# Clearing a spare table behind each early gather, and moving ten gathers behind the first stores

## The chip, the cores and the metric

The kernel runs on one core of a Trainium2 chip. The time is that of the device in microseconds; the kernel before took 567.21 us (median of three runs, 566.86 to 568.72). The core has five engines with a queue of instructions each: TensorE (PE; its weight loads are listed as PEld), VectorE (DVE), ScalarE (ACT), GpSimd (POOL) and SyncE (SP), which only issues transfers here. They wait for one another by semaphores. The gathers and scatters by a list of row numbers (indirect DMAs) are issued by GpSimd, which writes their descriptors.

## The reference

The input `x` is 32 signals of 120000 samples, cut into 938 frames of 128 (30016 rows in all). What is computed is

```
h = dct(frames)                                  # 128-point, orthonormal
h = h + lru(layernorm(h))                        # a complex diagonal recurrence along the frames, by FFT
y = layernorm(h)                                 # all 30016 rows
probs = softmax(y @ Wr, axis=0)                  # over the rows, for each of 8 experts
vals, idx = top_k(probs.T, 1024)                 # each expert takes its 1024 best rows
out_e = gelu(y[idx] @ W1 + b1) @ W2 + b2         # 128 -> 512 -> 128
out = h + sum over experts of vals * out_e, added at the rows idx
```

A row may be taken by several experts, so the answers of the experts are added to the output rows.

## The kernel before, in words

The first half of the time (to some 290 us) makes `h`, stores it to `out`, copies `out` to a second DRAM tensor `kept` (L636), and computes the logits into `far`. Then VectorE, ScalarE and TensorE find each expert's cutoff by counting (to 340 us), and turn it into row numbers: `extract`, `choose` and `number` (L1612, L1656, L1665) on VectorE with `ranks` and `place` on TensorE fill `index`, 128 rows by 64 columns, one column for each tile of 128 rows: expert e has the eight columns 8e to 8e+7. `number` signals `index_ready` for each half of an expert.

What follows is the expert stage. GpSimd gathers rows from `kept` into `found`, one indirect DMA for each column (`find`, L1884 to L1891), 64 in all. For each expert VectorE takes the moments of the gathered rows (`moments_of_found`, L1671, waits for the expert's eight gathers by `found_in`) and their scores (`score_of_found`, L1708), ScalarE normalises the rows (L841), TensorE transposes them (L1155), multiplies up (L1172) and, behind ScalarE's Gelu (L860), down (L1183), and VectorE writes bias and weight into `adds` (`answer`, L1724 to L1744) and signals `adds_ready` for each half of an expert. GpSimd scatters `adds` to `out` (`add`, L1893 to L1906), eight indirect DMAs for each expert. Expert 0's are plain stores of `found` plus the answer (L1906); those of the experts behind it add to what lies in DRAM (L1903). As experts share rows, the adds of an expert wait until all those of the expert ahead have landed (`added`, L1896).

The order on GpSimd's queue is written out by hand at the end (L1909 to L1919): first `FOUND_FIRST` gathers, then expert by expert its eight stores, with `FOUND_BETWEEN` gathers behind each until all 64 are issued. Before, these are 54 and 2, so two gathers stand in each of the five gaps behind experts 0 to 4, and none in the last two. VectorE's order of experts is at L1747 to L1800; it takes the moments of expert 7 between the answers of experts 5 and 6.

`e2` (L260) is 128 partitions by 2 x 128 f32. It holds the ends of the recurrence's blocks in the first half of the kernel and is not used in the expert stage.

Of the kernel before, what the change touches and what calls it, by code (L numbers as in the profile page):

```python
# [57 lines left out]
PAIRS = E // 2  # L58
BOUND_MARGIN, BOUND_FLOOR = 1.01**2, 1e-12
NEAREST_OF_BOUND = 0.98 * (1 - 1 / 1.01)  # L60
FOUND_FIRST = 54
WEIGHED_AFTER = {3: (3, 5), 5: (5, 7), 6: (7, 8)}
FOUND_BETWEEN = 2
COPIED_ROWS = 512
RING, SLOTS = 8, 4
TURN = RING * SLOTS
# [139 lines left out]
def build(nc, x, nu, theta, gamma_r, gamma_i, Wr, W1, b1, W2, b2, out):  # L206
# [13 lines left out]
    with ExitStack() as ctx:  # L220
        def sb(name, shape, dt=F32):
            return ctx.enter_context(nc.sbuf_tensor(name, shape, dt))
# [37 lines left out]
        e2 = sb("e2", [P, 2, COLS])  # L260
# [89 lines left out]
        def sem(name):  # L350
            return ctx.enter_context(nc.semaphore(name))
# [106 lines left out]
        down_copied = sem("down_copied")  # L458
        adds_ready = sem("adds_ready")
        added = sem("added")  # L460
        kept_in = sem("kept_in")

        e_moved = [sem(f"e_moved{group}") for group in range(3)]
# [1339 lines left out]
        def _(pool):  # L1803
# [80 lines left out]
            def find(n):  # L1884

                e, m = n // SLOT_TILES, n % SLOT_TILES
                if m % 4 == 0:
                    pool.wait_ge(index_ready, 2 * e + m // 4 + 1)
                pool.indirect_dma_start(found[:, n, :], None, kept,  # L1889
                                        bass.IndirectOffsetOnAxis(ap=index[:, n:n + 1], axis=0)  # L1890
                                        ).then_inc(found_in[e], 16)  # L1891

            def add(e):  # L1893

                if e:
                    pool.wait_ge(added, 128 * e)  # L1896
                for m in range(SLOT_TILES):
                    if m % 4 == 0:
                        pool.wait_ge(adds_ready, 2 * e + m // 4 + 1)
                    n = e * SLOT_TILES + m  # L1900
                    at_rows = bass.IndirectOffsetOnAxis(ap=index[:, n:n + 1], axis=0)
                    if e:
                        pool.indirect_dma_start(rows, at_rows, adds[:, n, :], None, compute_op=ALU.add  # L1903
                                                ).then_inc(added, 16)
                    else:
                        pool.indirect_dma_start(rows, at_rows, adds[:, n, :], None).then_inc(added, 16)  # L1906


            pool.wait_ge(kept_in, 16)  # L1909
            for n in range(FOUND_FIRST):  # L1910
                find(n)
            n = FOUND_FIRST
            for e in range(E):
                add(e)
                for _ in range(FOUND_BETWEEN):
                    if n < E * SLOT_TILES:
# [25 lines left out]
```

## Time and profile before

| what | value |
|---|---|
| median of three runs | 567.21 us (566.86 to 568.72) |
| the profiled execution | 567.38 us, span 565.6 us |
| PE, PEld busy | 416.6 us (74%), 324.7 us (57%) |
| DVE, ACT busy | 400.9 us (71%), 292.0 us (52%) |
| POOL busy | 300.7 us (53%), 213 instructions |
| gathers (L1889) | 64, 67.6 us busy, mean 1056 ns |
| plain stores (L1906) | 8, 7.8 us busy, mean 975 ns |
| adding stores (L1903) | 56, 88.7 us busy, mean 1583 ns |

The span is the time from the first to the last instruction of the profiled execution; its device time is a little longer. An instruction's row gives its start in us from the start of the span and its duration. For an indirect DMA on GpSimd the duration is the time in which GpSimd is at work on it, not that in which the data move; a reader finds the landing in who waited for it. In brackets stands how long the engine sat idle ahead of the instruction and what ended this; "issue" is an idle time for which the profile shows no wait.

### The profile page before, as it was taken

Reading aid. Unit: us, or ns where it says so; the run is one execution under the profiler, and the core shown is the slowest. Engines: PE = TensorE matmul, PEld = TensorE weight load, DVE = VectorE, ACT = ScalarE, POOL = GpSimd, SP = SyncE. Lnnn points to the kernel's source line nnn. Section 1 sums busy time; section 2 is a strip of 40 time slices with the busy share of each in tenths; the row PEclk is TensorE's granted clock in tenths of the full one; section 3 lists DMA queues with packets and bytes.
Section 4 is the critical chain, followed back from the end, with each engine's and each line's share of the span. In section 5 each row is a group of like instructions: output and inputs, shape, how many; then the busy total and the mean of one; then the engine's idle time right before and its main releaser. Section 6 shows DMA issues by size and latency. Waiting matters only on the chain.

```text
span 565.6 us, 12071 instructions
## 1 busy us (share of the span) xinstructions
PE 416.6 (74%) x4013; PEld 324.7 (57%) x4013; DVE 400.9 (71%) x1582; ACT 292.0 (52%) x560; POOL 300.7 (53%) x213
## 2 busy tenths in 40 slices
PE   6888879899888888889832334415899899994900
PEld 5777879866777778876521221102377666773700
DVE  4887979699568869789967657898856698616200
ACT  3787950047678973017766650006387778664400
POOL 0477750027668871005800001777777888888773
PEclk9999999999899999999955555555699999997965
DMA  8789706599877912669989990111232344443332
GB/s 174 141 198 280 170 13 133 129 195 257 235 154 153 161 29 68 140 193 286 261 258 340 341 327 17 42 47 46 52 91 87 38 74 77 75 71 37 32 31 20
DMA packets 86116, 77.44 MB, mean 137 GB/s; under 512 B 15022, under 2 KB 82930, under 8 KB 85810
## 3 DMA queue, kind: packets, MB, share of 16 engines
q1 hardware_dynamic: 68674, 64.52, 44.1%
q0 software_dynamic: 10368, 8.40, 10.3%
q10 hardware_dynamic: 7024, 3.89, 3.0%
q8 instruction: 27, 0.44, 0.3%
q14 instruction: 23, 0.19, 0.1%
HBM read 52.27 MB, written 39.39 MB: 162 GB/s over the span
## 4 chain that ended last, share of the span: by engine, by line
PE 34%; DVE 22%; POOL 13%; DMA 11%; issue 9%; ACT 7%; SPq 1%; ACTq 1%; DVEq 0%; POOLq 0%
POOL out L1903 11%; PE banks L1015 8%; PE banks L1042 5%; PE banks L941 5%; DMA xin<-in_x 4%; PE banks L1052 3%; ACT xn L692 3%; PE banks L1085 3%; DMA out<-hid,index 3%; PE banks L927 2%; DMA ring<-toeplitz 2%; PE banks L1183 2%; DVE xn L1563 2%; DVE hid L1714 2%; PE banks L1172 2%
## 5 line engine op out<-in xcount | busy, mean ns | idle before, releaser
L1263 DVE BATCH_NORM_STATS2 stats<-hid 120x6 f32<-120x128 f32 (+1 forms) x512 | 104.9, 278 | 17.5 <-ACT hid L683 17.0
L1889 POOL DMA_INDIRECT hid<-kept,index x64 | 67.6, 1056 | 88.3 <-DVE index L1668 69.5
L1903 POOL DMA_INDIRECT out<-hid,index x56 | 88.7, 1583 | 20.9 <-issue 14.9
L941 PE MATMUL banks<-const,xt 128*120 128x128 f32 x512 | 73.1, 287 | 11.1 <-ACT xt L678 10.7
L787 ACT ACTIVATE xt<-banks 128x480 f32<-128x480 f32 x64 | 36.3, 571 | 86.7 <-PE banks L1042 85.5
L941 PEld LDWEIGHTS banks<-const,xt 128*120 128x120 f32 x512 | 62.7, 189 | 19.8 <-ACT xt L678 13.7
L1811 POOL TENSOR_TENSOR small<-small,powers 120x16 f32<-120x16 f32 (+2 forms) x18 | 47.9, 2663 | 45.1 <-DVE small L1281 45.1
L1879 POOL TENSOR_TENSOR small<-small,powers 120x16 f32<-120x16 f32 x15 | 43.2, 2901 | 42.6 <-DVE small L1281 37.3
L1015 PE MATMUL banks<-xn,ring 122*120 122x128 f32 x512 | 59.0, 276 | 7.9 <-issue 3.4
L1015 PEld LDWEIGHTS banks<-xn,ring 122*120 122x120 f32 x512 | 57.6, 189 | 9.2 <-issue 8.4
L1172 PE MATMUL banks<-xt,w_ring 128*128 128x512 f32 x128 | 61.3, 615 | 0.0
L1183 PEld LDWEIGHTS banks<-w_ring,xn 128*128 128x128 f32 x512 | 59.8, 194 | 2.5 <-issue 2.4
L1183 PE MATMUL banks<-w_ring,xn 128*128 128x128 f32 x512 | 60.6, 278 | 0.0
L860 ACT ACTIVATE xn<-banks,b_cols 128x512 f32<-128x512 f32 x64 | 43.6, 687 | 30.7 <-PE banks L1172 28.3
L1464 DVE TENSOR_TENSOR hid<-hid,banks 120x512 f32 (+1 forms) x64 | 42.5, 685 | 13.3 <-PE banks L1015 12.7
L683 ACT ACTIVATE hid<-banks 120x512 f32<-120x512 f32 (+1 forms) x64 | 37.8, 591 | 10.0 <-PE banks L941 10.0
L678 ACT ACTIVATE xt<-banks 128x480 f32<-128x480 f32 x64 | 37.5, 588 | 10.3 <-PE banks L927 10.3
L927 PE MATMUL banks<-const,xin 120*128 120x120 f32 x256 | 37.8, 277 | 5.7 <-DMA xin<-in_x 5.7
L1042 PE MATMUL banks<-const,hid 120*128 120x120 f32 x256 | 39.2, 277 | 1.9 <-DVE hid L1464 1.0
L692 ACT ACTIVATE xn<-hid,small 120x128 f32<-120x128 f32 (+1 forms) x80 | 39.6, 596 | 1.8 <-DVE small L1382 1.8
L1172 PEld LDWEIGHTS banks<-xt,w_ring 128*128 128x128 f32 x128 | 23.2, 196 | 25.9 <-issue 20.2
L811 ACT ACTIVATE xn<-xn,trial 128x1920 uint16<-128x1920 uint16 x13 | 24.6, 1896 | 19.8 <-DVE trial L1576 16.1
(222 smaller groups left out, 687.8 us busy)
## 6 DMA issues: line engine op xcount, KB each, us to landing
kept<-out SPq DMA_DIRECT2D x1, 15008.0 KB, 51.1
xin<-in_x SPq DMA_DIRECT2D x28, 480.0 KB, 6.9
out<-hid SPq DMA_DIRECT2D x14, 960.0 KB, 11.0
w_ring<-in_L_ffn_W SPq DMA_DIRECT2D x16, 256.0 KB, 3.3
ring<-toeplitz SPq DMA_DIRECT2D x32, 112.5 KB
toeplitz<-ring SPq DMA_DIRECT2D x6, 545.0 KB, 11.1
out<-hid SPq DMA_DIRECT2D x2, 784.0 KB
xin<-in_x SPq DMA_DIRECT2D x4, 384.0 KB
```

Source lines behind the costliest of these rows:

```text
L692: ins = act.activation(xn[0:L, :, bass.ds(c * HB + b, 1)].rearrange("p k a -> p (k a)"), hid[:, bass.ds(c * HB + b, 1), :].rearrange("p a ...
L860: act.activation(acts[:, g, f], banks[:, 1 + f, :], ACT.Gelu, bias=b1_cols[:, FC * e + f:FC * e + f + 1]).then_inc(gelu_ready, 1)
L927: mm = pe.transpose(spread_rows[:, a, f], xin[:, n // 4, 2 * (n % 4) + a, f * D:(f + 1) * D], cut["identity"][0:L, 0:L].rearrange("p (q j) ...
L941: mm = pe.matmul(banks[0:L, 2 + n % 4, i * D:(i + 1) * D], xt[:, n % 2, i, :], cut["basis_t"], start=True, stop=True)
L1015: mm = pe.matmul(banks[0:L, 2 + n % 4, q * COLS:(q + 1) * COLS], lags[:, slot, (4 * (n % 2) + q) // WOVEN, 0:L, (4 * (n % 2) + q) % WOVEN] ...
L1042: mm = pe.transpose(banks[:, n % 2, j * L:(j + 1) * L], hid[:, c * HB + 4 * j + n, :], cut["identity"][0:L, 0:L])
L1172: pe.matmul(banks[:, 1 + f, :], w1_ring[:, e % 2, f * P:(f + 1) * P], xt_all[:, g], start=True, stop=True).then_inc(up_ready, 1)
L1183: mm = pe.matmul(banks[:, 5 + g, m * D:(m + 1) * D], acts[:, g, f, m * P:(m + 1) * P], w2_ring[:, e % 2, f, :], start=f == 0, stop=f == FC ...
L1263: ins = dve.bn_stats(stats[:, slot, b, :], hid[:, bass.ds(c * HB + b, 1), :].rearrange("p a k -> p (a k)"))
L1811: pool.tensor_tensor(small[:, slot, 4, columns], small[:, slot, 2, columns], powers[0:L, columns], ALU.pow).then_inc(done, 1)
L1889: pool.indirect_dma_start(found[:, n, :], None, kept, bass.IndirectOffsetOnAxis(ap=index[:, n:n + 1], axis=0)).then_inc(found_in[e], 16)
L1903: pool.indirect_dma_start(rows, at_rows, adds[:, n, :], None, compute_op=ALU.add).then_inc(added, 16)
```

## The change

Behind each of the gathers in front of the first store GpSimd clears `e2` with a memset. Each of these memsets but the first waits for the one ahead of it, by a new semaphore `paced`. `FOUND_FIRST` is 44 in place of 54, `FOUND_BETWEEN` 4 in place of 2. The number of gathers and stores and what they move stay as they were.

```diff
-FOUND_FIRST = 54
+FOUND_FIRST = 44
-FOUND_BETWEEN = 2
+FOUND_BETWEEN = 4
...
         added = sem("added")
+        paced = sem("paced")
...
             pool.wait_ge(kept_in, 16)
             for n in range(FOUND_FIRST):
                 find(n)
+                if n:
+                    pool.wait_ge(paced, n)
+                pool.memset(e2[:, :, :], 0.0).then_inc(paced, 1)
             n = FOUND_FIRST
             for e in range(E):
                 add(e)
```

With the new numbers the first 44 gathers are those of experts 0 to 4 and half of expert 5. The gap behind expert 0's stores gathers the rest of expert 5, the next two gaps expert 6, the last two expert 7. The last gather stands, as before, right ahead of expert 5's stores.

## Rows read from the trace of the kernel before

**Rows 1.** The page, part 1: busy time, share of the span, instructions.
```profile
PE 416.6 (74%) x4013; PEld 324.7 (57%) x4013; DVE 400.9 (71%) x1582; ACT 292.0 (52%) x560; POOL 300.7 (53%) x213
```
**Rows 2.** Busy time by stretches; the columns are named in the first line.
```profile
core 0: us, PE busy (x) PEld busy (x) DVE busy (x) ACT busy (x) POOL busy (x), PEclk, DMA share, GB/s
480.00:500.00 20.00, 20.00 (x123) 14.85 (x122) 12.87 (x55) 13.62 (x24) 16.43 (x12) 1.00 0.47 67
```
**Rows 3.** Timeline of GpSimd, store phase: start, duration, what, [idle before, releaser].
```profile
453.12 1.07 POOL L1889 DMA_INDIRECT hid<-kept,index  x1 [0.30 <-issue]
454.49 1.14 POOL L1889 DMA_INDIRECT hid<-kept,index  x1 [0.30 <-issue]
455.93 1.83 POOL L1903 DMA_INDIRECT out<-hid,index  x1 [0.31 <-DMA out<-hid,index]
...
474.08 1.62 POOL L1903 DMA_INDIRECT out<-hid,index  x1 [0.51 <-DMA out<-hid,index]
...
508.53 0.97 POOL L1889 DMA_INDIRECT hid<-kept,index  x1 [0.31 <-issue]
509.81 1.63 POOL L1903 DMA_INDIRECT out<-hid,index  x1 [0.30 <-issue]
...
543.21 1.55 POOL L1903 DMA_INDIRECT out<-hid,index  x1 [1.99 <-DMA out<-hid,index]
...
556.24 1.56 POOL L1903 DMA_INDIRECT out<-hid,index  x1 [0.30 <-issue]
```
**Rows 4.** Timeline of GpSimd, the gathers in front of the first store.
```profile
351.24 1.23 POOL L1889 DMA_INDIRECT hid<-kept,index  x1 [69.16 <-DVE index L1668]
352.78 0.95 POOL L1889 DMA_INDIRECT hid<-kept,index  x1 [0.30 <-issue]
...
355.29 2.69 POOL L1889 DMA_INDIRECT hid<-kept,index  x1 [0.30 <-issue]
...
362.43 0.94 POOL L1889 DMA_INDIRECT hid<-kept,index  x1 [0.30 <-issue]
...
424.93 1.00 POOL L1906 DMA_INDIRECT out<-hid,index  x1 [0.30 <-issue]
```
**Rows 5.** GpSimd by lines, 351 to 425 us: count, busy us, mean ns, idle before.
```profile
L1889 POOL DMA_INDIRECT hid<-kept,index x54 | 57.2, 1060 | 85.3 <-DVE index L1668 69.5 <-issue 15.8
```
**Rows 6.** Memsets of GpSimd: one group by lines, two in the timeline.
```profile
L1806 POOL MEMSET far<- 128x22 f32 x2 | 0.2, 118 | 0.0
...
217.14 0.90 POOL L1861 MEMSET xin<- 128x960 f16 x1 [3.53 <-DMA e<-xin]
218.10 0.13 POOL L1863 MEMSET xin<- 128x8 f16 x1
```
**Rows 7.** Timeline of VectorE in the front.
```profile
355.07 2.16 DVE L1624 TENSOR_TENSOR_SCAN xn<-xin,xn 128x960 f16<-128x960 f16 x1
...
367.22 1.63 DVE L1676 BATCH_NORM_STATS2 xn<-hid 128x6 f32<-128x128 f32 x8
...
400.19 0.57 DVE L1662 TENSOR_SCALAR xin<-xin,const 122x512 f16<-122x512 f16 x1
...
416.26 1.14 DVE L1742 SCALAR_TENSOR_TENSOR hid<-hid,setup 128x128 f32<-128x128 f32 x4
...
419.05 1.14 DVE L1742 SCALAR_TENSOR_TENSOR hid<-hid,setup 128x128 f32<-128x128 f32 x4
```
**Rows 8.** Timeline of VectorE: expert 7's moments and its last answer.
```profile
511.13 1.64 DVE L1676 BATCH_NORM_STATS2 xn<-hid 128x6 f32<-128x128 f32 x8 [11.24 <-DMA hid<-kept,index]
...
538.82 0.69 DVE L1738 TENSOR_TENSOR hid<-hid,setup 128x512 f32<-128x512 f32 x1
```
**Rows 9.** VectorE by lines, 351 to 425 us.
```profile
L1662 DVE TENSOR_SCALAR xin<-xin,const 122x512 f16<-122x512 f16 x13 | 6.1, 469 | 0.5
L1608 DVE TENSOR_SCALAR ring<-setup,bounds 128x1024 f16<-128x1024 f16 x12 | 5.0, 481 | 0.0
```
**Rows 10.** Timeline of TensorE: four transposes behind the pause, four later.
```profile
517.85 1.11 PE L1155 MATMUL banks<-const,xn 128*128 128x128 f32 x4 [8.31 <-ACT xn L841]
...
525.79 0.60 PE L1155 MATMUL banks<-const,xn 128*128 128x128 f32 x4
```

## What the change is predicted to do

> **What bounds the kernel now.** I read the page first: over the whole span TensorE is busiest (74%) and GpSimd busy for 53% [rows 1]. That share misleads, so I went to the busy time by stretches of 20 us: from 440 us on GpSimd is busy for some 16.5 of 20 us, and what it does there is nothing but indirect DMAs [rows 2]. The timeline of GpSimd shows what fills the other 3.5 us. Each indirect DMA is followed by 0.30 us in which GpSimd waits for nothing that is shown; a gather takes about 1.35 us from start to start there, an adding store 1.86 us (1.56 + 0.30) [rows 3]. Real waits are rare: 0.21 us over the usual gap at 474 us and the same again at 491 us, then 2.0 us twice, ahead of the last two blocks, where no gather stands between the adds [rows 3]. The front, from the first gather at 351.24 us to the first store at 424.93 us, is as dense: 54 gathers, the usual one 0.94 us + 0.30 us gap, with a few long ones (2.69 us at 355.29) [rows 4, 5]. So from 351 us to 557.8 us GpSimd is one chain in which every microsecond put in comes out at the end, unless it falls into one of the short waits. What the others need lies ahead of it: the first expert's rows are ready to store at 420.19 us (419.05 + 1.14), GpSimd comes to them at 424.93 [rows 4, 7].
>
> **The sum, part by part.** The profiled execution took 567.38 us, 1.8 us more than its span, and lies 0.2 us over the median of 567.21; the sum is made on 567.38.
>
> *The clears.* 44 memsets of 128x256 f32 enter GpSimd's own stream, one behind each of the first 44 gathers. The trace has no memset of this size and none behind a gather. Its memsets fit a line: 118 ns for 22 elements, 0.90 us for 960, so 0.83 ns an element, and 256 elements give 118 + 234 x 0.83 = 312 ns [rows 6]. From the end of the 960-element one (217.14 + 0.90) to the start of the next there are 0.06 us [rows 6]. So 0.31 to 0.37 us each if the 0.30 us gap stays with the gather beside it. From below: the gap of 0.30 us is as long as the memset, and if GpSimd's data path is free in it, the memset costs nothing. From above: the memset gets a gap of its own like a gather's, 0.37 + 0.30 = 0.67 us. I take 0.37, the nearest row with its short gap, as the gap of 0.30 appears behind DMAs only. 44 x 0.37 = 16.3 us; ends 0 and 29.5 us.
>
> *The wait.* Each memset but the first waits for the one ahead of it. Behind it on GpSimd's queue stands the next gather, and for that all the rest. The memset waited for lies a whole gather back, done some 1.2 us before, so I cost the wait at nothing. If it did cost a semaphore's way through, that is inside the upper end above.
>
> *The front.* Before: 73.7 us for 54 gathers. 57.2 us of that is busy [rows 5]; 54 x 0.94 is 50.8, so 6.4 us are stalls. After: 44 x (0.94 + 0.31) = 55.0, the same 6.4 us of stalls (what causes them comes ahead of 394 us, and stays in the front), and 16.3: 77.7 us. The first store starts at 351.24 + 77.7 = 428.9 us, 4.0 us later.
>
> *The ten gathers moved behind stores.* Twenty are left for the five gaps, four for two in each. A pair costs 2.81 us at 453.12 to 455.93 and 2.61 us at the last gap (both at most 1.4 each) [rows 3]; ten more at 1.35 are 13.5 us, all on the chain. They swallow the waits for the adds' landing that exist in those gaps, twice 0.2 us: -0.4. The two waits of 2.0 us lie in gaps that get no gathers, and stay.
>
> *VectorE against the memset.* The long gather starts at 355.29 inside a scan of VectorE that ends at 357.23, and ends 0.75 us behind it, three such in all; and a tensor-scalar of VectorE at 400.19 takes 0.57 us, beside the other of its line in a mean of 0.47 [rows 4, 7, 9]. Each engine delays the other at times. I add 0.5 us for memsets held back, between 0 and 3 (half of the gathers' 6.4).
> The Trainium skill says (SBUF - State Buffer, Who interferes with whom) that a VectorE instruction with two SBUF inputs holds back only GpSimd work that reads SBUF, and that two-port modes hold back any. By that rule the scans delay gathers, which read their index, and not memsets, and the half microsecond is for the tensor-scalars alone; the long gather agrees with it, no row here shows a memset beside a scan.
>
> *Is anything else late?* The first eight gathers: the eighth starts at 362.43, and a gather lands 2.6 us after its start (508.53 to 511.13), so 365.0; VectorE takes it at 367.22. With 7 x 0.37 = 2.6 us more it lands at 367.6: VectorE loses 0.4 us and has 4.7 + 4.0 to spare before the first store [rows 3, 4, 7, 8]. The last expert's rows: their last gather still stands right ahead of the sixth block of adds, so the path from it through VectorE, ScalarE and TensorE to answers ready at 539.51 (538.82 + 0.69) keeps its 3.7 us ahead of the eighth block at 543.21, and its second half another 7.4 us (four stores) [rows 3, 8]. TensorE will idle up to 17 us longer before it, as the last gather comes so much later, and be colder: behind 8.3 us of idling its first four transposes took 1.11 us, later ones 0.60 [rows 10]. If all its 20 us of work there went at half speed, that would be at most 20 us later against 11 us of room, and 9 us at the end; as rows 10 show it back at 0.60 eight microseconds on, I count 0.
>
> Sum: 4.0 + 13.5 - 0.4 + 0.5 = 17.6 us, on 567.38: **585.0 us** (0.3% of this time, 1.7 us, is what a measurement can tell from no change). With 0.31 for each memset it is 582; with the waits and stalls favourable 580.
>
> **Rivals.**
> *A, the memset falls into the gap.* The 0.30 us is then time in which the next DMA is being prepared and the data path idle. For it: the gap is the same ahead of gathers, stores and behind both. Against it: the gap is never less, as if it belonged to the DMA. The 44 gathers then end at 351.24 + 61.4 = 412.6 us, but the first half of the first expert's rows is ready only at 417.4 (416.26 + 1.14 = 417.40 us, the second half at 420.19 [rows 7]), and GpSimd idles for 4.8 us. So the front gives back 7.5 us at most, against 13.1 for the moved gathers: 567.4 - 7.5 + 13.1 = 573.0 us. Even free memsets make the kernel slower. Half hidden (0.18 us each) the first store comes at 420.5 and the end at 576.
>
> *B, the memset brings its own gap or a change of code.* The first store behind two gathers takes 1.83 us, later ones 1.55 to 1.62 [rows 3]; the first gather after a long pause took 1.23 for 0.95 [rows 4]. With 0.67 us each: 44 x 0.30 = 13.2 more, 598 us.
>
> *C, VectorE is locked out.* The memset holds what VectorE needs while it waits for the gather ahead. 25 tensor-scalars and 3 scans at least lie in the front on VectorE [rows 7, 9]. If each waits half of a 1.62 us period, they lose 28 x 0.81 = 22.7 us; VectorE has 8.7 us to spare before 428.9, so the first store comes 14 us later still: 599 us. It decides from 0.31 us per instruction on. Against it: the delays seen beside gathers are 0.16 us, not 0.8.
> The Trainium skill (GPSIMD Reference, under its section When to use GPSIMD, and Instruction dispatch) says that two of the eight cores make the descriptors and each core begins its share of the next instruction when its own is done; by that six cores would begin the clear during the gather, and with the whole-instruction lock of the SBUF page VectorE would be shut out for most of the period, which is case C. No row here shows a memset behind a gather.
>
> *D, faster.* GpSimd gets in VectorE's way less with a gather every 1.6 us than every 1.25, the first expert's answers come earlier, the memset is hidden as in A, and it takes the stalls of 6.4 us on itself. The time falls below 567.4 only if the first store starts before 424.9 - 13.1 = 411.8 us, 5.6 us ahead of 417.4. Best case: 44 x 1.25 = 55.0 us of front, first store at 406.2, end at 567.4 - 18.7 + 13.1 = 561.8 us. What speaks for it is that stalls on both sides are there; against it, the delays that VectorE shows beside gathers are 0.1 to 0.2 us on some of its instructions, and 5.6 us would need 30 of them.
>
> **Chances.** The sum as forecast 0.62 (its own range 577 to 593); A 0.07 with 0.08 for half hidden; B 0.11; C 0.08; D 0.04. Range 573 to 602: below it lie D and half of A (0.08), above it the worse half of C and of B with a cold TensorE (0.1). Faster by over 0.3% is most of D, 0.03; within 0.3% the rest of D and a little of A, 0.03; slower 0.94.
>
> **What would show it.** In the changed kernel's trace: 44 rows of memset of 0.31 us on GpSimd between gathers, start to start of the gathers 1.62 us in place of 1.25; the first plain store at 429; five gaps with four gathers, each 5.4 us; the last store's start at 573.8 in place of 556.24. Under A the start to start stays 1.25 and the first store waits for VectorE's answers at 417.4. Under B the memset row or the gap on one of its sides is over 0.3 us longer than reckoned. Under C VectorE's tensor-scalars in the front grow from 0.4 us towards 1 us and GpSimd shows a wait for VectorE ahead of the first store. The forecast is wrong if GpSimd's stream has such a wait, or if the rate of the first 44 pairs is off 1.62 us by over 0.2.

## The result, and the profile after

The changed kernel takes 576.49 us (median of 10 runs, 574.58 to 580.99) against 567.56 us for the kernel before in the same rounds (565.95 to 573.42): ratio 1.015, 95% interval 1.011 to 1.019, so slower by 6.3 to 10.7 us, 8.9 by the medians. Forecast were 585.0 us, 17.6 more than the profiled execution. The time lies in the stated range of 573 to 602 us and the kernel did get slower, but the forecast of the size is twice too large. The time is that of "A, half hidden" (576 us), a case to which the prediction gave 0.08.

The two profiled executions are 567.38 and 575.14 us. What the page of the changed kernel says of GpSimd and of the whole (busy us, share, instructions):

```profile
PE 417.3 (73%) x4013; PEld 325.0 (57%) x4013; DVE 402.3 (70%) x1582; ACT 291.8 (51%) x560; POOL 314.4 (55%) x257
```

44 instructions more on GpSimd and 13.7 us more busy; the others as in [rows 1]. The timeline of GpSimd in the changed kernel, the front (start, duration, what, idle before):

```profile
350.87 1.23 POOL L1890 DMA_INDIRECT hid<-kept,index  x1 [69.29 <-DVE index L1669]
352.11 0.32 POOL L1915 MEMSET e<- 128x256 f32 x1
352.60 0.96 POOL L1890 DMA_INDIRECT hid<-kept,index  x1 [0.17 <-issue]
...
355.53 2.29 POOL L1890 DMA_INDIRECT hid<-kept,index  x1 [0.17 <-issue]
...
377.39 1.51 POOL L1890 DMA_INDIRECT hid<-kept,index  x1 [0.17 <-issue]
...
391.24 2.75 POOL L1890 DMA_INDIRECT hid<-kept,index  x1 [0.17 <-issue]
...
416.53 0.95 POOL L1890 DMA_INDIRECT hid<-kept,index  x1 [0.17 <-issue]
417.47 0.33 POOL L1915 MEMSET e<- 128x256 f32 x1
417.97 0.95 POOL L1890 DMA_INDIRECT hid<-kept,index  x1 [0.17 <-issue]
...
419.42 1.01 POOL L1907 DMA_INDIRECT out<-hid,index  x1 [0.17 <-issue]
```

Here is the answer to the main question. The clear's row begins at the moment the gather's row ends (416.53 + 0.95 = 417.48), and 0.17 us stand between it and the next gather. Nothing is left of the 0.30 us of [rows 4] ahead of the clear. From gather to gather it is 0.95 + 0.33 + 0.17 = 1.44 to 1.45 us (416.53 to 417.97), against 1.25 before: a clear costs 0.20 us and not 0.37. The first store starts at 419.42 us where [rows 4] have 424.93.

The store phase of the changed kernel, by the same view:

```profile
450.21 1.02 POOL L1890 DMA_INDIRECT hid<-kept,index  x1 [0.30 <-issue]
451.54 0.98 POOL L1890 DMA_INDIRECT hid<-kept,index  x1 [0.30 <-issue]
452.81 0.94 POOL L1890 DMA_INDIRECT hid<-kept,index  x1 [0.30 <-issue]
454.06 0.95 POOL L1890 DMA_INDIRECT hid<-kept,index  x1 [0.30 <-issue]
455.31 1.80 POOL L1904 DMA_INDIRECT out<-hid,index  x1 [0.30 <-issue]
...
533.36 1.55 POOL L1904 DMA_INDIRECT out<-hid,index  x1 [2.02 <-DMA out<-hid,index]
...
549.96 1.55 POOL L1904 DMA_INDIRECT out<-hid,index  x1 [2.01 <-DMA out<-hid,index]
...
562.98 1.56 POOL L1904 DMA_INDIRECT out<-hid,index  x1 [0.30 <-issue]
```

Four gathers take 5.10 us (450.21 to 455.31). The short waits of [rows 3] for the adds' landing are gone, the two of 2.0 us have stayed. From the first store to the last it is 143.6 us for 131.3 before.

So the 7.7 us between the spans are: the first gather 0.4 us earlier, the front (first gather to first store) 68.6 us for 73.7 (-5.1), the store phase +12.2, and 1.0 more from the last store's start to the end. The front is shorter although it holds 44 clears, since ten gathers have left it. VectorE in the changed kernel's timeline, its three scans first:

```profile
354.90 2.16 DVE L1625 TENSOR_TENSOR_SCAN xn<-xin,xn 128x960 f16<-128x960 f16 x1
...
375.97 2.17 DVE L1625 TENSOR_TENSOR_SCAN xn<-xin,xn 128x960 f16<-128x960 f16 x1
...
391.08 2.16 DVE L1625 TENSOR_TENSOR_SCAN xn<-xin,xn 128x960 f16<-128x960 f16 x1
...
417.20 1.14 DVE L1743 SCALAR_TENSOR_TENSOR hid<-hid,setup 128x128 f32<-128x128 f32 x4
419.98 1.14 DVE L1743 SCALAR_TENSOR_TENSOR hid<-hid,setup 128x128 f32<-128x128 f32 x4
...
517.86 1.65 DVE L1677 BATCH_NORM_STATS2 xn<-hid 128x6 f32<-128x128 f32 x8 [17.35 <-DMA hid<-kept,index]
...
546.57 0.69 DVE L1739 TENSOR_TENSOR hid<-hid,setup 128x512 f32<-128x512 f32 x1
```

and two of its groups by line, 345 to 425 us, before (L1608, L1662) and after (L1609, L1663):

```profile
L1608 DVE TENSOR_SCALAR ring<-setup,bounds 128x1024 f16<-128x1024 f16 x16 | 6.7, 480 | 0.0
L1662 DVE TENSOR_SCALAR xin<-xin,const 122x512 f16<-122x512 f16 x14 | 6.5, 464 | 0.5
```

```profile
L1609 DVE TENSOR_SCALAR ring<-setup,bounds 128x1024 f16<-128x1024 f16 x16 | 7.9, 555 | 0.0
L1663 DVE TENSOR_SCALAR xin<-xin,const 122x512 f16<-122x512 f16 x14 | 6.1, 439 | 0.5
```

The first expert's answers are ready at 418.34 and 421.12 us, 0.9 later than in [rows 7] and 1.3 later when counted from the first gather; GpSimd needs the first at 419.42. So the margin has shrunk from 7.5 to 1.1 us, and there is no wait. The two kinds of tensor-scalar are not locked out: 555 ns for 480, 439 for 464. The longer ones of the first kind add up to 1.2 us, about what VectorE is later.

### The profile page after: what moved, and what is told of

Read it like the earlier page. It is cut to its first block, busy times and chain, and to the rows that moved or that the text cites. A ratio compares the mean times of both kernels' runs of the same rounds, so it can differ in the third digit from the quotient of the medians.

```text
span 573.3 us, 12115 instructions
## 1 busy us (share of the span) xinstructions
PE 417.3 (73%) x4013; PEld 325.0 (57%) x4013; DVE 402.3 (70%) x1582; ACT 291.8 (51%) x560; POOL 314.4 (55%) x257
## 4 chain that ended last, share of the span: by engine, by line
PE 36%; DVE 22%; POOL 10%; DMA 10%; ACT 9%; issue 8%; SPq 1%; ACTq 1%; DVEq 0%; POOLq 0%
POOL out L1904 8%; PE banks L1016 7%; PE banks L1043 5%; PE banks L942 4%; PE banks L1173 4%; PE banks L1184 4%; PE banks L1053 3%; DMA xin<-in_x 3%; ACT xn L693 3%; PE banks L1086 3%; DMA ring<-toeplitz 2%; DVE xn L1564 2%; DVE hid L1715 2%; DVE xn L1625 2%; ACT hid L684 1%
## 5 line engine op out<-in xcount | busy, mean ns | idle before, releaser
L1890 POOL DMA_INDIRECT hid<-kept,index x64 | 65.9, 1029 | 82.5 <-DVE index L1669 69.3
L1728 DVE TENSOR_TENSOR hid<-banks,b_all 128x512 f32<-128x512 f32 x16 | 11.0, 689 | 34.8 <-PE banks L1184 34.7
```

What stands on the lines that cost most here:

```text
L1890: pool.indirect_dma_start(found[:, n, :], None, kept, bass.IndirectOffsetOnAxis(ap=index[:, n:n + 1], axis=0)).then_inc(found_in[e], 16)
```

## The experiments

**The order alone**

```diff
--- before
-FOUND_FIRST = 54
+FOUND_FIRST = 44
...
-FOUND_BETWEEN = 2
+FOUND_BETWEEN = 4
```

> The new order (44 gathers ahead, four in each gap) with no clears. Theory 1 (each clear costs 0.20 us net, and the ten moved gathers are on GpSimd's chain): 44 gathers end at about 412 us, the first store waits for the first expert's answers at 417.4 us, some 5 us of idling, then five gaps 12 to 13 us longer in all; time before + 5 to 6 us. Rival (the moved gathers cost nothing, all of the loss is the clears'): time as before or less.

Measured: 573.76 us against 568.39, ratio 1.0114 (1.0076 to 1.0152), so 4.3 to 8.6 us slower, without a single clear. GpSimd's timeline in this kernel:

```profile
416.53 1.00 POOL L1906 DMA_INDIRECT out<-hid,index  x1 [5.09 <-DVE hid L1742]
...
559.63 1.56 POOL L1903 DMA_INDIRECT out<-hid,index  x1 [0.30 <-issue]
```

GpSimd is through with its gathers 5.1 us too early and stands idle for VectorE; the store phase takes 143.1 us. The front's gain is cut off at 7.5 us, the price in the gaps, 11.8 us, is paid in full. The rival, that all of the loss is the clears', falls.

**The order, halfway**

```diff
--- before
-FOUND_FIRST = 54
+FOUND_FIRST = 49
...
-FOUND_BETWEEN = 2
+FOUND_BETWEEN = 3
```

> Order alone, halfway: 49 gathers ahead and three in each gap, no clears. Theory (a gather costs 1.25 to 1.35 us wherever it stands on GpSimd's chain, and the 5 us that 44 and four lose is the idling for the first expert's answers): the first store at 418.7 us, behind the answers (415 to 418 us), so without idling; 6.2 us less in front, 6 to 6.5 us more in the gaps; time as before within 1 us. Rival (a gather behind stores is dearer in itself, by the share of the 5.6 us that falls to it): half of the loss of 44 and four, + 2.5 to 3 us.

Measured: 569.13 against 568.72 us, ratio 1.0004 (0.9983 to 1.0025): no change. GpSimd's first and last store:

```profile
420.41 1.00 POOL L1906 DMA_INDIRECT out<-hid,index  x1 [0.30 <-issue]
...
557.43 1.56 POOL L1903 DMA_INDIRECT out<-hid,index  x1 [0.30 <-issue]
```

The first answer is ready at 419.29 us here (VectorE's L1742, 418.15 + 1.14), 1.1 us ahead of the store, so GpSimd does not idle. Moving five gathers from the front to the gaps costs nothing that the times show as long as GpSimd has no idle time ahead of the first store. Half of the loss of 44 and four would have been 0.6%, outside the interval. So the loss of the order alone is in the main the idle time, not a dearer gather.

**The clears alone**

```diff
--- after
-FOUND_FIRST = 44
+FOUND_FIRST = 54
...
-FOUND_BETWEEN = 4
+FOUND_BETWEEN = 2
```

> A clear behind each of the first 54 gathers, order as before (54 and 2). Theory 1: start to start of the gathers 1.44 us for 1.25, the first store 54 x 0.20 = 10.7 us later, time before + 10 to 11 us. Rival (the clears stand in time that is idle anyway): no change.

Measured: 577.61 against 568.39 us, ratio 1.0177 (1.0137 to 1.0216), 7.8 to 12.3 us slower. GpSimd's first gather and first store:

```profile
352.15 1.23 POOL L1890 DMA_INDIRECT hid<-kept,index  x1 [69.33 <-DVE index L1669]
...
435.61 1.01 POOL L1907 DMA_INDIRECT out<-hid,index  x1 [0.17 <-issue]
```

The first store is 10.7 us later than in [rows 4], but 0.9 of that is a later first gather. The front is 83.5 us for 73.7, so 9.8 longer: 54 clears at 0.195 are 10.5 us, and the three long gathers are 0.75 us shorter in all. The order alone costs some 6 us and the clears alone some 10; 44 clears for these 54 would be 8.6. Together the parts would be 14 to 15 us, and the change costs 8.9: its clears fill the 5 us in which the order alone leaves GpSimd idle.

**A clear of one element**

```diff
--- the clears alone
-                pool.memset(e2[:, :, :], 0.0).then_inc(paced, 1)
+                pool.memset(e2[:, 0, 0:1], 0.0).then_inc(paced, 1)
```

> As the kernel with clears alone, but each clear writes one element of each partition, not 256. Theory 1 (the gap of 0.30 us behind a gather becomes 0 ahead of the clear and 0.17 ahead of the next gather, whatever the clear's size): 0.95 + 0.10 + 0.17 = 1.22 us from gather to gather, 0.03 less than before, time before - 1 to - 2 us. Rival 1 (the wait and the change of instruction cost 0.2 us, the clear itself is hidden): 1.44 us from gather to gather and before + 10 us. Rival 2 (0.30 us is the least from one DMA's end to the next one's start): 1.25 us, no change.

Measured: 568.30 against 568.39 us, ratio 0.9994 (0.9966 to 1.0022), no change. GpSimd's timeline:

```profile
361.33 0.31 POOL L1915 MEMSET e<- 128x1 f32 x1
361.63 1.18 POOL L1890 DMA_INDIRECT hid<-kept,index  x1
...
369.36 0.94 POOL L1890 DMA_INDIRECT hid<-kept,index  x1 [0.19 <-issue]
370.30 0.12 POOL L1915 MEMSET e<- 128x1 f32 x1
370.61 0.94 POOL L1890 DMA_INDIRECT hid<-kept,index  x1 [0.19 <-issue]
```

1.25 us from gather to gather (369.36 to 370.61), to the hundredth what it is with nothing between. Theory 1 said 1.22 and a gain; the second rival holds: from the end of one DMA's row to the start of the next there are 0.30 to 0.31 us behind all 54 gathers, and work put there is free until it is used up. As theory 2: **a clear costs max(0, its usual row + 0.17 - 0.30) us.** It goes by the usual row: a few rows of these smallest clears are stretched to 0.2 or 0.3 us, as at 361.33, and the next gather still starts 0.30 us behind the gather ahead, with nothing left between it and the clear.

**Clears of 64 and of 128 elements**

```diff
--- the clears alone
-                pool.memset(e2[:, :, :], 0.0).then_inc(paced, 1)
+                pool.memset(e2[:, 0, 0:64], 0.0).then_inc(paced, 1)      # 0:128 in the other
```

> Order as before, clears of 64 elements behind 54 gathers. Theory 2 (from one DMA's end to the next one's start are at least 0.30 us; a clear between them costs only what clear + 0.17 us is over that): clear 0.15 to 0.17 us, start to start 1.27 to 1.29 us, before + 1 to 2 us. Rival (a clear of any size over one element costs 0.2): before + 10 us.

> As above with 128 elements. Theory 2: clear 0.21 us, start to start 1.33 us, 54 x 0.08 = 4 to 5 us over before. Rival (a step, not a slope): + 0 or + 10 us.

Measured: 64 elements ratio 0.9998 (0.9975 to 1.0020), 128 elements 1.0077 (1.0044 to 1.0111). The timelines, 64 first:

```profile
370.74 0.95 POOL L1890 DMA_INDIRECT hid<-kept,index  x1 [0.16 <-issue]
371.69 0.17 POOL L1915 MEMSET e<- 128x64 f32 x1
372.02 0.95 POOL L1890 DMA_INDIRECT hid<-kept,index  x1 [0.16 <-issue]
```

```profile
368.44 0.95 POOL L1890 DMA_INDIRECT hid<-kept,index  x1 [0.17 <-issue]
369.39 0.22 POOL L1915 MEMSET e<- 128x128 f32 x1
369.77 0.95 POOL L1890 DMA_INDIRECT hid<-kept,index  x1 [0.17 <-issue]
```

1.28 and 1.33 us from gather to gather. For 64 elements the 54 x 0.03 = 1.6 us are seen in the rows: the front of this profiled execution is 75.2 us for 73.7. The times do not show them: their interval ends at +1.1 us, so of the expected 1 to 2 us only the lowest part fits, and the price of 0.03 us rests on the rows alone. For 128 elements 4 to 5 us were expected and the interval is 2.5 to 6.3 us. The cost rises with the clear's length once its row is over about 0.13 us; it is a slope, not a step.

**Clears of 512 elements**

```diff
--- after
-                pool.memset(e2[:, :, :], 0.0).then_inc(paced, 1)
+                pool.memset(ring_all[:, 3, 0:4, :], 0.0).then_inc(paced, 1)
```

> The changed kernel with clears of 512 elements for 256, in a part of another table that is free in this stage. Theory 1 (the clear's own time is on the chain): each clear 0.21 us longer, 0.54 us, start to start 1.66 us; 44 x 0.21 = 9.4 us more than the changed kernel, before + 18 us. Rival 1 of the small clears (the size is hidden): as the changed kernel, before + 9 us.

Measured: ratio 1.0320 (1.0283 to 1.0358), 586.18 us, 18 us over before. The timeline:

```profile
370.92 0.95 POOL L1890 DMA_INDIRECT hid<-kept,index  x1 [0.17 <-issue]
371.86 0.55 POOL L1915 MEMSET ring<- 128x512 f32 x1
```

The gap of 0.17 us is the same, the clear 0.22 us longer; the mean of all 44 is 564 ns.

**Fewer waits**

```diff
--- after
-                if n:
+                if n and n % 8 == 0:
                     pool.wait_ge(paced, n)
-                pool.memset(e2[:, :, :], 0.0).then_inc(paced, 1)
+                pool.memset(ring_all[:, 2 + n % 8 // 4, 2 * (n % 4):2 * (n % 4) + 2, :], 0.0).then_inc(paced, 1)
```

> The changed kernel with the 44 clears going round eight free tables of 256 elements, so that only every eighth clear waits for clears ahead (5 waits for 43). Theory 2 (the waits are free, as what they wait for is long done): start to start 1.44 us, time as the changed kernel. Rival (the 0.17 us ahead of the gather, or part of the clear's row, is the wait's): start to start under 1.40 us and 2 to 7 us less than the changed kernel.

`ring_all` is a table that is free in this stage; the clears write it in place of `e2`. Measured: 576.35 us, ratio to before 1.0149 (1.0100 to 1.0197), the changed kernel's own 1.015. The timeline:

```profile
370.62 0.33 POOL L1915 MEMSET ring<- 128x256 f32 x1
371.12 0.95 POOL L1890 DMA_INDIRECT hid<-kept,index  x1 [0.17 <-issue]
```

Neither the clear nor the 0.17 us has changed with the wait gone, so the wait is free, as the prediction had it, and the 0.17 us are not the wait's. The times alone would leave room for 2 us; the rows decide. That the 0.17 us belong to the DMA behind them is likely, but no run has a clear with something other than a DMA behind it.

**Clears behind the adding stores**

```diff
--- before
                         pool.indirect_dma_start(rows, at_rows, adds[:, n, :], None, compute_op=ALU.add
                                                 ).then_inc(added, 16)
+                        if n > 8:
+                            pool.wait_ge(paced, n - 8)
+                        pool.memset(e2[:, :, :], 0.0).then_inc(paced, 1)
```

(with the semaphore `paced`, and nothing behind the gathers)

> Order as before, no clears behind gathers, one of 256 elements behind each of the 56 adding stores, each waiting for the one eight ahead. Theory 2, if it holds behind stores too: store to store 1.86 + 0.20 = 2.06 us, before + 56 x 0.20 = 11 us, less up to 0.7 where a wait for landing hides the last clear of a block: + 10 to 11 us. Rival (the adding store's longer descriptor work takes its 0.30 us otherwise): another number from store to store, from 1.86 (hidden) to 2.36.

The count in that text was off: each of these clears waits for the one just ahead of it, not for one eight back. Measured: 576.79 us, ratio 1.0175 (1.0134 to 1.0216), 7.6 to 12.3 us slower. The timeline:

```profile
460.96 0.92 POOL L1908 MEMSET e<- 128x256 f32 x1
462.05 1.57 POOL L1904 DMA_INDIRECT out<-hid,index  x1 [0.17 <-issue]
463.04 0.91 POOL L1908 MEMSET e<- 128x256 f32 x1
464.12 1.57 POOL L1904 DMA_INDIRECT out<-hid,index  x1 [0.17 <-issue]
```

From store to store 2.07 us for 1.86, so 0.21 more: the rule holds here too. The clear's row looks quite different, though. It begins 0.58 us before the store's row ends and lasts 0.91, but it ends 0.33 us behind the store's end (463.62 and 463.95), as behind a gather. Read alone, 56 x 0.91 = 51 us would be a wrong price for it.
The Trainium skill says (GPSIMD Engine Reference, Instruction dispatch) that each of GpSimd's cores starts its share of the next instruction as soon as its own is done; a row that begins inside the one ahead fits that, though no run here shows the cores singly.

## Why the prediction missed in size

**The clears' own length was nearly right.** 0.31 us from the line through [rows 6]; the rows have 0.32 to 0.34, six of 44 have 0.38 to 0.50 (each beside a tensor-scalar of VectorE's L1609 or L1663), mean 347 ns.

**The step that failed is the choice of 0.37 us for each on the chain.** It rested on "if the 0.30 us gap stays with the gather beside it". It does not stay: by the rows the clear takes the first 0.13 us of it, and only 0.17 us remain ahead of the next DMA. With 0.195 each (1.445 - 1.25) the term is 8.6 us, not 16.3. That is 7.7 of the 9.8 us between forecast (17.6) and profiled difference (7.8); the stalls (1.9), the moved gathers (0.9) and the earlier first gather (0.4), less 1.0 at the end, make up the rest. The prediction had both ends, 0 and 0.67 us, and case A for the lower one. Against A it held that "the gap is never less, as if it belonged to the DMA". The one-element clear shows that a gap can be the least distance from DMA to DMA and still be usable by something else.

The signs that the prediction named for being wrong did not tell the two apart. GpSimd has no wait for VectorE, and 1.44 us from gather to gather is 0.18 off the 1.62, inside the 0.2 allowed. Half hidden clears, a case of its own with the end at 576, would be 1.43: a sign is of use only if it is narrower than the distance to the nearest rival.

**The front's stalls.** Taken as 6.4 us unchanged; the three long gathers are 2.29, 1.51 and 2.75 us for 2.69, 2.66 and 1.96, and all stalls in the front some 5 us, clears' included. The extra 0.5 us for clears held back is in that, so this term was mis-sized by 1.5 to 2 us. A gather that starts inside a scan of VectorE ends 0.75 us behind the scan, before and after (378.90 for a scan that ends at 378.14), so what it loses depends on how late in the scan it starts, and the clears have shifted that. Two clears whose rows lie within scans, at 355.03 and 376.90 us, take the usual 0.33 us, of which the prediction had no row.

**The moved gathers.** 13.5 - 0.4 = 13.1 us forecast, 12.2 measured, since the third and fourth of a gap take 1.25 us and not 1.35 (452.81 to 454.06). The direction was right, and the experiments with 44 and 49 confirm what case A said of it: less than 13.1 us can be won back in front, since the first expert's answers set a floor. That floor is the first half of the answers (417.40 us); the 420.19 us of the prediction's first paragraph is the second half, which only the fifth store needs, at 430.08.

**Rivals.** B (a gap of its own, 0.67 us) and C (VectorE locked out) fall by the rows above; of C there is 0.08 us on each tensor-scalar of one kind, where 0.31 would have decided. D (faster) falls: the first store would have had to come before 411.8 us. The prediction's "even free memsets make the kernel slower" is shown by the order alone, ratio 1.0114.

**TensorE before the last expert.** In the changed kernel:

```profile
524.58 1.12 PE L1156 MATMUL banks<-const,xn 128*128 128x128 f32 x4 [14.41 <-ACT xn L842]
```

It idled 14.4 us for 8.3, where the prediction allowed up to 17 more, and the first four transposes took 1.12 us for 1.11 [rows 10]; the last answer is ready at 547.26 us, 2.7 us ahead of the block that stores it (549.96), where the prediction had 3.7 us kept. No cost, as reckoned.

**The end.** The 1.0 us more between the last store's start and the end of the span go with the order and not with the clears: it is 9.2 to 9.4 us in the six kernels with 54 and 2, with clears or without, and 10.2 to 10.4 in the five with 44 and 4 or 49 and 3. The prediction had no term for it; what causes it stays open.

## What to carry to other kernels

A gap that the profile calls "issue" need not be the property of the instruction beside it: before it is added to a new instruction's price, reckon the case that the new one runs inside it, and give that case its weight when no row decides. Where an engine's queue is the bound, moving work along it is free only until the engine has to wait for something else; the margin at that point (here 7.5 us) is the most that a move can win. Two edits that meet such a margin from both sides do not add up: the order costs 6 us alone, 44 clears would cost 8.6, and together they cost 9.

## What the runs showed of the hardware

- Between two indirect DMAs on GpSimd the end of the first's row and the start of the second's are 0.30 us apart. A memset of GpSimd between them usually leaves 0.17 us (0.19 with one element) ahead of the second; where a row of 1 or 64 elements is stretched, less, down to nothing, and the second DMA is no later. Start to start of gathers by the clear's size: none 1.25, 1 element 1.25, 64 elements 1.28, 128 elements 1.33, 256 elements 1.44, 512 elements 1.66 us or a little more.
- A memset row behind an adding store begins 0.58 us before that store's row ends and is 0.91 us long, against 0.33 behind a gather, while it makes the next store only 0.21 us later.
- A gather that starts inside a 2.16 us scan of VectorE ends 0.75 us behind the scan (six of six, before and after); two memsets within a scan took their usual 0.33 us.
- Semaphore waits on GpSimd for an instruction long done cost nothing that 43 waits against 5 would show.
